# Second self attention: scores over 32 rows in two row tiles of TensorE, one masked copy of the queries, more of the vector work on GpSimd

**Trace summary.** How to read it: one execution, slowest core, us unless ns; L and a number is a source line. 1 busy time by engine, 2 the same in 40 slices (tenths; PEclk the granted TensorE clock), 3 DMA queues, 4 the chain that set the end, 5 groups by cost and what they waited for, 6 DMA issues and landing times. The chain is left out here.

```text
span 3089.7 us, 96068 instructions
## 1 busy us (share of the span) xinstructions
PE 2745.6 (89%) x29966; PEld 2244.2 (73%) x29967; DVE 2095.8 (68%) x6074; ACT 1742.6 (56%) x6327; POOL 1390.0 (45%) x3361
## 2 busy tenths in 40 slices
PE   2399999799999999878789699999998999999995
PEld 2298899666666666567567588888886788888884
DVE  1266666466666666574334389999996688888886
ACT  1166666455555555413556477777775666666663
POOL 0033333223333333256764477777774343434342
PEclk7699999899999999989999899999998999999997
DMA  9311111111111111023332211111111000000000
GB/s 219 40 55 54 54 54 54 45 31 39 36 37 36 37 38 35 23 71 87 78 76 66 61 39 42 44 43 41 46 38 31 22 27 25 26 25 26 24 21 11
DMA packets 270642, 143.26 MB, mean 46 GB/s; under 512 B 52000, under 2 KB 264480, under 8 KB 270496
## 3 DMA queue, kind: packets, MB, share of 16 engines
q1 hardware_dynamic: 261792, 123.45, 15.7%
q0 software_dynamic: 8704, 17.97, 1.8%
HBM read 84.54 MB, written 48.51 MB: 43 GB/s over the span
## 5 line engine op out<-in xcount | busy, mean ns | idle before, releaser
L1407 ACT ACTIVATE pr<-psS,small 128x128 f32<-128x128 f32 x1024 | 364.5, 387 | 184.4 <-DVE small L1497 166.7
L1814 ACT ACTIVATE pr<-psT 120x512 f32<-120x512 f32 (+1 forms) x512 | 278.0, 595 | 279.3 <-PE psT L1720 279.3
L1560 POOL TENSOR_SCALAR self_Qx<-self_qk,headmask 128x128 f32<-128x128 f32 x1024 | 369.3, 382 | 0.0
L1859 DVE TENSOR_REDUCE small<-psS 128x4 f32<-128x992 f32 x256 | 303.5, 1186 | 93.4 <-PE psS L1724 93.3
L1710 PE MATMUL psT<-cross_Qm,cross_xf 32*120 32x512 f32 (+1 forms) x1024 | 307.3, 643 | 33.9 <-DVE cross_xoT L1907 30.6
L926 ACT ACTIVATE pr<-psS,small 128x120 f32<-128x120 f32 x512 | 185.7, 392 | 173.4 <-DVE small L1108 170.7
L1369 PEld LDWEIGHTS psS<-self_qk,self_Qx 128*128 128x128 f32 x2048 | 254.9, 193 | 18.6 <-issue 0.3
L1369 PE MATMUL psS<-self_qk,self_Qx 128*128 128x128 f32 x2048 | 257.2, 276 | 0.0
L1407 ACT ACTIVATION_READ_ACCUMULATOR pr<-psS,small 128x1 f32 x1024 | 230.1, 225 | 0.0
L2328 DVE SCALAR_TENSOR_TENSOR experts_bgh<-experts_bth,psS 128x256 f32<-128x256 f32 x144 | 60.7, 422 | 198.2 <-ACT experts_bth L2201 198.2
L1715 PE MATMUL psS<-cross_xf,cross_Qm 32*128 32x248 f32 x1024 | 193.9, 429 | 0.5 <-DVE small L1859 0.5
(11 more groups left out here) (344 smaller groups left out, 8101.0 us busy)
## 6 DMA issues: line engine op xcount, KB each, us to landing
self_parts<-results SPq DMA_DIRECT2D x64, 192.0 KB, 2.4
experts_xb<-slots SPq DMA_DIRECT2D x144, 65.0 KB, 1.9
slots<-zeros SPq DMA_DIRECT2D x72, 128.0 KB, 5.3
self_near<-in_x SPq DMA_DIRECT2D x128, 64.0 KB, 1.9
between<-self_xo SPq DMA_DIRECT2D x128, 64.0 KB, 1.6
cross_x<-between SPq DMA_DIRECT2D x128, 64.0 KB, 1.8
cross_res<-between SPq DMA_DIRECT2D x128, 64.0 KB, 1.8
cross_cx<-in_ctx SPq DMA_DIRECT2D x128, 60.0 KB, 1.9
```

What stands on the lines that cost most here:

```text
L1407: last = act.activation(pr[e.slot % 4][:, cols], K.S[e.slot % 2][:, cols], ACT.Exp, bias=nmax[e.slot % 4][:, n:n + 1], accum_out=tot[k.slo ...
L1560: last = pool.tensor_scalar(Qx[b.slot % 2][:, h, :], qk[b.slot][:, 0:P], K.headmask[:, h:h + 1], 1.0, ALU.mult, ALU.mult)
L1814: act.activation(PT[k][0:sizes[ck], half], T[0:sizes[ck], half], ACT.Exp).then_inc(exped, 1)
L1859: dve.tensor_reduce(out, src, AX.X, ALU.max, negate=True).then_inc(maxed, 1)
```

**Timings so far.**

- median time, 3 runs: 3092.89 us
- the profiled execution's own time: 3091.44 us
- its span: 3089.7 us
- stretch from 1774 to 2362 us, about the stage (588 us): PE busy: 584.04 us
- same stretch: DVE, ACT, POOL busy: 531.74, 428.64, 454.50 us
- same stretch: granted TensorE clock: 1.00
- a stretch of 92 us in its middle (2000 to 2092): PE, DVE, ACT, POOL busy: 91.75, 84.40, 67.75, 71.78 us

**Reference program.**

```python
qkv = x @ w_qkv
q, k, v = jnp.split(qkv, 3, axis=-1)
q, k, v = (to_heads(q), to_heads(k), to_heads(v))      # 16 heads of 8 features
q = _apply_rope(q, cos, sin)
k = _apply_rope(k, cos, sin)
scores = jnp.einsum('bhqd,bhkd->bhqk', q, k) * scale
causal = jnp.tril(jnp.ones((S, S), dtype=bool))
scores = jnp.where(causal, scores, jnp.finfo(scores.dtype).min)
attn = jax.nn.softmax(scores, axis=-1)
out = jnp.einsum('bhqk,bhkd->bhqd', attn, v)
out = out.transpose(0, 2, 1, 3).reshape(B, S, D)
return out @ w_out
...
x = _layernorm(x + _L1_attn_ref(x, L1_attn_w_qkv, L1_attn_w_out), axis=-1)
```

**Modification.**

`Qx` goes; `Qm` holds four masked copies of the queries, one for each place m of a head in a group of 32 rows. A score's matmul reads the 32 rows of its group g, and the two groups of a unit alternate, each into its own bank. The heads are then ordered (g, m), the output rows (m, g), and `w_out` is loaded with its rows in that order, by 16 transfers in place of one. On GpSimd: the sum of the three parts (two additions of 128 x 128, was one reduction on VectorE), the rotary sum (128 x 256), the masked queries (128 x 512, one instruction), the spread of the inverse sums (128 x 128) and both normalisations. On VectorE the copy of V is one instruction and no longer four, and the maxima stand behind the statistics of the parts. TensorE's transpose of the inverse sums stands before the scores and no longer behind the first of them.

```diff
+
+            *[(K.rw[32 * m + HD * g:32 * m + HD * g + HD, 5, :], D["L1_attn_w_out"][32 * g + HD * m:32 * g + HD * m + HD, :])
+              for m in range(4) for g in range(4)],
             (causal[:], D["c_causal"]), (K.alibi[:], D["c_alibi"]),
...
+        two = [sb(f"two{i}", [P, P]) for i in range(2)]
         whole = [sb(f"whole{i}", [P, P]) for i in range(2)]
...
+        Qm = [sb(f"Qm{i}", [P, J * P]) for i in range(2)]
+        Vx = [sb(f"Vx{i}", [P, NH * 32 + 32]) for i in range(ring)]
         pr = K.pr
-        nmax = [sb(f"nmax{i}", [P, per_unit]) for i in range(4)]
+        nmax = [sb(f"nmax{i}", [P, 8]) for i in range(4)]
         tot = [sb(f"tot{i}", [P, NH]) for i in range(ring)]
...
+        span = (-4 * units, 2 * ring * units, (nseq - 3) // ring * ring * units, (nseq + behind + 2) * units)
+        wq, wk, wv, wout = (K.rw[:, n, :] for n in (0, 1, 2, 5))
+        rows = lambda g: slice(32 * g, 32 * g + 32)
...
                     if j == units - 1 and bank(a):
                         o = i + (-behind)
                         last = None
                         if b.live:
-                            need(pe, proj_sb, b.done())
+                            need(pe, halves, b.done(2))
                         else:
                             need(pe, shared_sb, (a - 1).done())
                         if o.live:
...
                     if u.live:
-                        need(pe, masked, u.done())
                         need(pe, exped, (u - 2).done())
-                        if not cross:
-
+                        for half in range(2):
+                            pe.matmul(K.S[u.slot % 2][:, 512 * half:512 * half + 512], K.identb[:], K.causal[:],
+                                      start=True, stop=False)
+                    turn_sums(u - 3)
+                    if u.live:
+                        need(pe, masked, i.done())
+                        for m in range(J):
                             for half in range(2):
-                                pe.matmul(K.S[u.slot % 2][:, 512 * half:512 * half + 512], K.identb[:], K.causal[:],
-                                          start=True, stop=False)
-                        for n, h in enumerate(heads(j)):
-                            if n == 1:
-                                turn_sums(u - 3)
-                            last = pe.matmul(K.S[u.slot % 2][:, n * wide:n * wide + keys], Qx[i.slot % 2][:, h, :],
-                                             qk[i.slot][:, P:P + keys], start=cross,
-                                             stop=cross or n % 4 == 3)
-                        last.then_inc(S_ps, 1)
-                    else:
-                        turn_sums(u - 3)
+                                g = 2 * j + half
+                                last = pe.matmul(K.S[u.slot % 2][:, 512 * half + m * P:512 * half + (m + 1) * P],
+                                                 Qm[i.slot % 2][rows(g), m * P:(m + 1) * P], qk[i.slot][rows(g), P:2 * P],
+                                                 start=False, stop=(m == J - 1))
+                                if m == J - 1:
+                                    last.then_inc(S_ps, 1)
                     if t.live:
-                        last.then_inc(O_ps, 1)
+                        for n, (g, m) in enumerate(heads(tj)):
+                            h = J * g + m
+                            last = pe.matmul(W[3][rows(m), 0:P], Vx[k.slot][:, 32 * h:32 * h + 32],
+                                             pT[t.slot % 2][:, n * P:(n + 1) * P], start=(g == 0), stop=(g == G - 1))
+                            if n >= 4:
+                                last.then_inc(O_ps, 1)
                 pipeline(pe, step, uring, ucount, *span)
...
                         k = item(e)
                         need(act, inverted, (k - 4).done())
-                    for n, h in enumerate(heads((u.slot - 1) % units)):
-                        if t.live and n == (1 if cross else 2):
-                            need(act, O_ps, (t - 2).done())
+                    for n, (g, m) in enumerate(heads((u.slot - 1) % units)):
+                        if t.live and n == 2:
+                            need(act, O_ps, (t - 2).done(J))
                             need(act, pT_ps, t.done(2))
-                            turn(t, 1, act.copy).then_inc(pT_sb[1], 1)
+                            act.copy(pT[t.slot % 2][:, 512:1024], W[1][:]).then_inc(pT_sb[1], 1)
                         if e.live:
-                            cols = slice(n * wide, n * wide + keys)
+                            cols = slice(n * P, (n + 1) * P)
+                            at = G * m + g
                             last = act.activation(pr[e.slot % 4][:, cols], K.S[e.slot % 2][:, cols], ACT.Exp,
-                                                  bias=nmax[e.slot % 4][:, n:n + 1], accum_out=tot[k.slot][:, h:h + 1])
+                                                  bias=nmax[e.slot % 4][:, n:n + 1], accum_out=tot[k.slot][:, at:at + 1])
                     if e.live:
                         last.then_inc(exped, 1)
...
                         need(dve, pT_ps, t.done(2, 1))
-                        turn(t, 0, dve.tensor_copy).then_inc(pT_sb[0], 1)
-                    if j == 0:
-                        if b.live:
-                            need(dve, proj_ps, b.done())
...
-                            else:
-                                for s in range(2):
-                                    dve.tensor_tensor(spun[s][:], W[2][:, 2 * s * P:2 * (s + 1) * P],
-                                                      K.rope[:, 2 * s * P:2 * (s + 1) * P], ALU.mult).then_inc(halves, 1)
-                                dve.wait_ge(halves, b.done(2))
-                                dve.tensor_tensor(qk[b.slot][:], spun[0][:], spun[1][:], ALU.add).then_inc(proj_sb, 1)
+                        dve.tensor_copy(pT[t.slot % 2][:, 0:512], W[0][:]).then_inc(pT_sb[0], 1)
+                    if j == 0 and b.live:
+                        need(dve, proj_ps, b.done())
+                        need(dve, spun_sb, (b - 2).done())
+                        for s in range(2):
+                            dve.tensor_tensor(spun[b.slot % 2][:, s, :], W[2][:, 2 * s * P:2 * (s + 1) * P],
+                                              K.rope[:, 2 * s * P:2 * (s + 1) * P], ALU.mult).then_inc(halves, 1)
                     r = u - 3
                     if r.live and r.slot % units == units - 1:
-
                         k = item(r)
+                        need(dve, O_ps, r.done(J))
                         need(dve, inv_ps, k.done())
                         dve.tensor_copy(invT[k.slot % 2][:], W[3][:, P:2 * P]).then_inc(invT_sb, 1)
...
-                        if not cross and b.live:
-                            need(dve, O_ps, (b - 4).done(units))
-                            put(b.slot, 0, P, W[2][:, P:2 * P], None)
+                        if b.live:
+                            need(dve, O_ps, (b - 4).done(units * J))
+                            dve.tensor_copy(Vx[b.slot][:].rearrange("p (g r) -> p g r", g=G)[:, :, 0:P].rearrange(
+                                "p g (m a) -> p g m a", a=32)[:, :, :, 0:HD],
+                                W[2][:, P:2 * P].rearrange("p (g m d) -> p g m d", g=G, m=J))
...
                     q = i + 3
                     if q.live and j == 0:
-                        need(dve, parts_in[q.slot], q.landed())
-                        need(dve, pnormed, (q - 2).done())
-                        dve.tensor_reduce(whole[q.slot % 2][:], parts[q.slot][:].rearrange("p a d -> p d a"), AX.X,
-                                          ALU.add).then_inc(pjoined, 1)
                         need(dve, pjoined, q.done())
                         dve.bn_stats(pstats[q.slot % 2][:], whole[q.slot % 2][:]).then_inc(pcounted, 1)
                         need(dve, pcounted, q.done())
                         need(dve, peased, (q - 2).done())
-                    if q.live and j == 1:
-                        need(dve, plnroot, q.done())
-                        need(dve, shared_ps, (q - 4).done())
-                        need(dve, x_out[q.slot], (q - 4).landed())
-                        dve.tensor_scalar(x[q.slot][:], whole[q.slot % 2][:], pmv[q.slot % 2][:, 0:1], prs[q.slot % 2][:, 0:1],
-                                          ALU.subtract, ALU.mult).then_inc(pnormed, 1)
-                    if j == 0:
-                        n = i + (-1 - behind)
-                        if n.live:
-                            need(dve, lnroot, n.done())
-                            need(dve, stored[n.slot], (n - 4).landed())
-                            dve.tensor_scalar(xo[n.slot][:], y[n.slot % 2][:], mv[n.slot % 2][:, 0:1], rs[n.slot % 2][:, 0:1],
-                                              ALU.subtract, ALU.mult).then_inc(normed, 1)
+                    if u.live:
+                        need(dve, S_ps, u.done(2))
```

(125 more changed lines are left out.)

56 lines of the change are left out of this document (12 added, 44 removed).

**Forecast.** A chain through GpSimd was to replace TensorE's pace: 8.4 us a sequence for 9.2, 64 sequences giving about 50 us off 3093, less one or two for small loads and filling: 3044 us (3012 to 3074).

**Outcome.** The edit hardly moved the run time (+0.17%).

The kernel after takes 3093.93 us (median of 32 runs, 3090.41 to 3101.23), the kernel before 3088.10 us (32 runs beside them, 3084.06 to 3095.60). The ratio is 1.0017, 95% interval 1.0010 to 1.0023: 5.8 us slower. The profiled execution has a span of 3095.3 us, granted clock 0.953 over the whole.

What follows compares the result with a forecast made beforehand.

Steps and rivals of the forecast that it cites:

- The mechanism: In the stage, a chain through GpSimd's spread of the inverse sums and TensorE's next scores sets 8.4 us a sequence.
- the term of two normalisations: In GpSimd's program ahead of the spread: two normalisations of about 0.38 us each, within about 3.1 us with small steps.
- The rest of the sum: Chain per sequence: GpSimd 3.1 us plus spread 0.46, TensorE's transpose to next shared matmuls 3.2, VectorE's statistics 1.5 behind them.
- The next loop: Within a unit of the stage: last exponential, eight transposes (about 1.1 us) and ScalarE's copy, put at 7.8 us a sequence.
- The small loads: Extra small loads, together with one more step of filling, were to give back one or two us of the gain.
- The way to the other side: GpSimd slower beside VectorE by 1 us in the chain: 9.4 us a sequence, kernel about 3106 us; chance of slower 0.07.
- halve the scores: In the stage, two heads at once halve the scores' 4.0 us a sequence, leaving PE about 7.2 us of work.

**Why the prediction was wrong.**

Forecast were 3044 us (3012 to 3074) and a chance of 0.88 of a faster kernel; measured were 3093.93 us against 3088.10 us before, ratio 1.0017 (1.0010 to 1.0023).

**The main cause: the gain was turned into a wait for GpSimd.** The row tiles cut the scores of a unit from 1.95 to 1.16 us, and TensorE, VectorE and GpSimd lost 11, 19 and 13 us of work in a stretch of 92 us. But one sequence took 9.2 us before and after. After the change a loop closes through GpSimd, whose program does both powers, two additions and two normalisations before it spreads the inverse sums, and TensorE's next scores stand behind the transpose of that spread; in 92 us TensorE waited 9.3 us for it. With that one instruction moved ahead of the normalisations, all work kept, the stage fell from 585.2 to 548.2 us and the kernel to 0.9897 (0.9877 to 0.9917) of the kernel before.

**The mechanism was forecast, its size was not.** The prediction named this loop and gave it 8.4 us a sequence. The step that failed is the term of two normalisations at about 0.38 us each on GpSimd. None of the rows that the prediction names shows a normalisation on GpSimd or 0.38 us; that is the time of the old masked copies, a product with a column and a constant:

```profile
L1560 POOL TENSOR_SCALAR self_Qx<-self_qk,headmask 128x128 f32<-128x128 f32 x160 | 57.7, 382 | 0.0
```

The normalisations, a difference times a column, took 0.80 and 0.79 us, together 0.8 us more than assumed, and the loop came to 9.2 us. That this is the old pace looks like chance: the old one was TensorE's own work (busy for 91.75 of 92 us), the new one the length of this loop. That this term is the one is shown by its doses: with a constant in place of the second column the two took 0.15 us less, and the stage was 10.6 us shorter (585.2 to 574.6); with products in place of the differences they took 0.45 and 0.37 us, and it fell to 548.5 us.

The rest of the sum held less well than its total suggests. Its terms, 3.1 and 0.46 us for GpSimd, 3.2 for TensorE and 1.5 for VectorE, add up to 8.3 us and not 8.4. Over 52 periods GpSimd took 4.34 us (forecast 3.56), TensorE 3.57 (3.2) and VectorE 1.30 (1.5). TensorE's part was thus put 0.37 us too short, and VectorE's part and the slip in the sum happened to make up for it: with normalisations of 0.38 us these parts would give 9.27 - 0.83, or 8.4 us (an estimate). That the printed total fits is luck.

**The next loop was put too short.** The prediction put a loop of the last exponential, the transposes and ScalarE's copy at 7.8 us a sequence. With GpSimd out of the way a sequence took 8.63 us. In the trace the scores of a first unit, the maxima, the exponentials, the transposes, the projections and the next scores follow one another; that these make the loop is read there and not tested. So with every GpSimd term right, the forecast would still have been some 15 us too low (63.5 x 0.23 us).

**The small loads were put at one or two microseconds and cost all of the loss.** The output weights arrive in 16 transfers. Each holds SyncE, which issues them, for 0.34 us, 5.43 us in all, and the zero fills and the first self attention's loads are issued behind them by the same engine. With one transfer in their place (which leaves the rows in the old order) the ratio was 0.9993 (0.9983 to 1.0004); with the 16 in a later group, in front of the same zero fills, it stayed 1.0019 (1.0009 to 1.0029).

**The way to the other side** was named as GpSimd operations slowed by VectorE beside them, by 1 us in the chain. The GpSimd part did grow by 0.8 us, for another reason: the normalisations took 792 to 804 ns in each of 64 sequences, and 0.37 to 0.45 us beside the same engines once the operation was a product.

**The row tiles work.** With four heads of a unit in one tile and then four in the other, so that the tiles no longer run together, the kernel took 1.0181 (1.0160 to 1.0202) of the kernel before, 42.7 us more in the stage than after. Without two tiles at once GpSimd's chain makes the kernel clearly slower. But the pair did not halve the scores as forecast: they went from 4.0 to 2.3 us a sequence, and TensorE's busy time to 8.1 and not 7.2 us. The Trainium skill, "TensorE: Matmul & The Clock Gate", Part 3, says that matmuls in different row groups run concurrently in the array; this trace agrees, with 1.16 us against 1.71 us for 16 instructions.

**What to carry to other kernels.**

When vector work moves to a slower engine, don't only compare that engine's total with the pace: write down what its program does between the last thing it must wait for and the first thing others wait for, and put what others wait for first. One instruction's place was worth 37 us here, while 11 to 19 us less work in 92 us on three engines had brought nothing. Price an operation by a row of the same operation, not only of the same shape. A reordering of weights made of many small transfers is paid in the issuing engine's program, by all that it issues later: here 16 of them cost about 5 us, even where nobody waited for those weights.

**What the runs showed of the hardware that was not expected.**

- GpSimd's scalar operation over 128 x 128 in fp32 takes 0.37 us as a product by a column and a constant, 0.45 us as a product by two columns, 0.72 us as a difference with a column times a constant, 0.80 us as a difference with a column times a column. VectorE took 0.43 and 0.35 us for the same normalisations. The Trainium skill, "GPSIMD Engine Reference", section 3.1, measures an fp32 addition over 2048 columns at 1.96 times VectorE's time; the ratio here is 1.8 to 2.3 for the normalisations, and no run here timed the page's case.
- Score matmuls over 32 rows in a single tile took 1.71 us for 16 instructions, over 128 rows 1.95 us. Two tiles in turn made it 1.16 us, not half of either.
- 16 transfers of 4 KB cost SyncE 0.34 us each to issue, nearly the 0.43 us of most other loads of the set-up.
